# Order of the first loads in a two-layer attention and feed-forward kernel: value weights ahead of context tiles

**Profiler page.** One profiled execution on the slowest core, in us unless ns is written; L12 is line 12 of the kernel. 1 busy time (PEld: TensorE's weight loads), 2 busy tenths in 40 slices (PEclk: granted clock), 3 DMA queues, 4 the chain that ended last, 5 costly groups with the idle time before them and its releaser, 6 DMA issues.

```text
span 629.5 us, 9678 instructions
## 1 busy us (share of the span) xinstructions
PE 621.1 (99%) x3131; PEld 512.3 (81%) x3131; DVE 396.6 (63%) x805; ACT 340.5 (54%) x713; POOL 296.2 (47%) x262
## 2 busy tenths in 40 slices
PE   7999999999999999999999999999999999999997
PEld 5886887888888878888888888888888888888886
DVE  6984627677767476377367458547647736735854
ACT  4475333333333488467458458557646745844833
POOL 2440101212216178477378377466646737824721
PEclk9999999999999999999999999999999999999999
DMA  8303001422202220220201102022022020000201
GB/s 306 129 2 133 1 32 35 134 79 88 70 34 32 67 68 1 67 67 2 67 3 64 32 34 67 0 67 67 0 67 67 0 67 35 32 0 0 67 1 68
DMA packets 22332, 33.83 MB, mean 54 GB/s; under 512 B 5809, under 2 KB 6241, under 8 KB 22313
## 3 DMA queue, kind: packets, MB, share of 16 engines
q1 hardware_dynamic: 22016, 33.19, 16.4%
q10 hardware_dynamic: 296, 0.39, 0.2%
HBM read 32.53 MB, written 1.05 MB: 53 GB/s over the span
## 4 chain that ended last, share of the span: by engine, by line
PE 95%; DVE 2%; ACT 1%; DMA 1%; issue 0%; SPq 0%; ACTq 0%
PE bank L358 27%; PE bank L360 27%; PE bank L359 27%; PE bank L860 9%; PE bank L659 1%; DMA wv_raw<-in_L_xattn_Wkv_dram 1%; PE bank L670 1%; PE bank L648 1%; PE bank L604 1%; PE bank L681 1%; PE bank L569 0%; ACT prob L1292 0%; DVE wv_lo L1480 0%; DVE probT_lo L1727 0%; PE bank L933 0%; PE bank L595 0%
## 5 line engine op out<-in xcount | busy, mean ns | idle before, releaser
L510 POOL TENSOR_TENSOR prob<-prob,exp_inv 128x512 f32<-128x512 f32 x128 | 132.8, 1041 | 78.3 <-DVE exp_inv L1722 78.2
L1292 ACT ACTIVATE prob<-bank,neg_max 128x512 f32<-128x512 f32 x128 | 88.5, 692 | 48.5 <-DVE neg_max L1717 48.3
L1727 DVE TENSOR_TENSOR probT_lo<-bank,probT_hi 128x512 fp32r<-128x512 f32 x128 | 87.1, 686 | 39.0 <-ACT probT_hi L1301 39.0
L1301 ACT CAST probT_hi<-bank 128x512 fp32r<-128x512 f32 x128 | 73.5, 588 | 30.0 <-PE bank L860 29.5
L1717 DVE TENSOR_REDUCE neg_max<-bank 128x1 f32<-128x512 f32 x128 | 86.9, 683 | 0.0
L860 PEld LDWEIGHTS bank<-ident,prob 128*128 128x128 f32 x512 | 59.5, 140 | 10.4 <-POOL prob L510 1.0
L860 PE MATMUL bank<-ident,prob 128*128 128x128 f32 x512 | 66.9, 273 | 1.0 <-DVE probT_lo L1727 0.9
L1711 DVE SCALAR_TENSOR_TENSOR q_lo<-bank,bias_q,q_hi 128x512 fp32r<-128x512 f32 x32 | 24.0, 750 | 57.9 <-ACT q_hi L1277 57.9
L490 POOL TENSOR_TENSOR w_lo<-w_raw,w_hi 128x1024 fp32r<-128x1024 f32 x7 | 16.7, 2387 | 81.7 <-ACT w_hi L1237 81.7
L358 PE MATMUL bank<-k_hi,q_hi 128*128 128x512 f32 x128 | 54.1, 423 | 0.0
L1277 ACT ACTIVATE q_hi<-bank,bias_q 128x512 fp32r<-128x512 f32 x32 | 22.1, 689 | 58.1 <-PE bank L360 58.1
(11 more groups left out here) (219 smaller groups left out, 1392.7 us busy)
## 6 DMA issues: line engine op xcount, KB each, us to landing
wq_raw<-in_L_xattn_Wq_dram SPq DMA_DIRECT2D x32, 256.0 KB, 3.2
wo_raw<-in_L_xattn_Wo_dram SPq DMA_DIRECT2D x32, 256.0 KB, 3.0
w_raw<-in_L_ffn_w_dram SPq DMA_DIRECT2D x7, 512.0 KB, 3.5
w_raw<-in_L_ffn_w2t_dram SPq DMA_DIRECT2D x7, 512.0 KB, 3.6
wk_raw<-in_L_xattn_Wkv_dram SPq DMA_DIRECT2D x2, 1024.0 KB, 9.1
ctx_raw<-in_ctx_dram SPq DMA_DIRECT2D x2, 512.0 KB, 5.4
wv_raw<-in_L_xattn_Wkv_dram SPq DMA_DIRECT2D x2, 512.0 KB, 6.1
x<-in_x_dram SPq DMA_DIRECT2D x2, 512.0 KB, 8.6
```

The source lines that it names most:

```text
L510: nc.gpsimd.tensor_tensor(prob[:, u % 4, :], prob[:, u % 4, :], exp_inv[:, u:u + 1].to_broadcast([P, CTX]), ALU.mult).then_inc(prob_made, 1)
L1292: nc.scalar.activation(prob[:, u % 4, :], s_bank(u), ACT.Exp, bias=neg_max[:, u:u + 1], accum_out=exp_sum[:, u:u + 1]).then_inc(exp_made, 1)
L1301: nc.scalar.copy(probT[quad % 2][0][:, :, j * P:(j + 1) * P], bank[2 + u % 2][:, :].rearrange("p (m n) -> p m n", m=MT)).then_inc(pT_hi, 1)
L1727: nc.vector.tensor_tensor(probT[quad % 2][1][:, :, j * P:(j + 1) * P], bank[2 + u % 2][:, :].rearrange("p (m n) -> p m n", m=MT), probT[qu ...
```

**Starting point.**

| what | value |
| --- | --- |
| time, median of 3 runs | 631.86 us (631.72 to 631.89) |
| profiled execution, its own time | 631.33 us |
| its span | 629.5 us |
| TensorE (PE) busy | 621.1 us (99%) |
| VectorE (DVE) busy | 396.6 us (63%) |
| ScalarE (ACT) busy | 340.5 us (54%) |
| GpSimd (POOL) busy | 296.2 us (47%) |
| chain that ended last, by engine | PE 95%, DVE 2%, ACT 1%, DMA 1% |

**Reference program.**

```python
x = x + fake_quant(layernorm(x)) @ fake_quant(ctx)          # per batch
x = x + sparse_ffn(layernorm(x), c1_w, c2_w, w1, w2t)
x = x + cross_attention(layernorm(x), ctx, Wq, bq, Wkv, bkv, Wo, bo)
x = x + routed_lora(layernorm(x), route_w, A, Bw)

# in cross_attention (32 heads, 8 key and value heads of 128):
k_, v_ = jnp.split(ctx @ Wkv + bkv, 2, axis=-1)
```

**Patch.** The loads are issued in the order value weights rows 0 and 1, context tiles 0 and 1, value weights rows 2 and 3, where the order was context, weights, weights. ScalarE casts the first two row blocks before context tile 0 and the last two before context tile 1. VectorE subtracts in the same order and copies the scalars before context tile 0. Sizes and all other orders stay the same.

```diff
@@ SyncE
-            ctx_tiles(0)
             for half in range(2):
                 rows = slice(2 * half, 2 * half + 2)
+                if half == 1:
+                    ctx_tiles(0)
                 sp.dma_start(wv_raw[:, rows, :], wkv_cols[:, rows, NKV * HDIM:NKV * HDIM + 512]).then_inc(ld_wv[half], 16)
             ctx_tiles(1)
@@ ScalarE
+            value_weights_high(0, range(2))
             context_high(0)
-            value_weights_high(0, range(2))
+            value_weights_high(0, range(2, KD))
             context_high(1)
-            value_weights_high(0, range(2, KD))
             context_high(2)
@@ VectorE
-            context_low(0)
             value_weights_low(0)
             value_weights_low(1)
             dve.wait_ge(ld_scal, 64)
             nc.vector.tensor_copy(scal_rows[:, :], scal_in[:, 0:1].to_broadcast([4, P])).then_inc(scal_spread, 1)
-            context_low(1)
+            context_low(0)
             value_weights_low(2)
             value_weights_low(3)
+            context_low(1)
```

**Outcome.** Run time stayed within half a per cent, up by 0.35%.

| | before | after |
| --- | --- | --- |
| time, median of 7 runs each | 631.78 us (631.17 to 631.89) | 633.89 us (633.44 to 634.43) |
| span of the profiled execution | 629.5 us | 631.9 us |
| TensorE busy | 621.1 us | 621.8 us |

The ratio is 1.0035 with a 95% interval of 1.0026 to 1.0044: the change makes the kernel 2.1 us slower. TensorE's busy time rose by only 0.7 us, so the rest of the loss stands as idle time. That alone does not say what caused it; the experiments divide it.

The account below looks back on a forecast made before the run. TensorE, busy almost without a gap after twelve microseconds, sets the end. The context dependency delays the first projection 0.8 us; with the slow pace the delay is 1.5 us, all passed on: 633.3 us, range 632.4 to 634.1.

Parts of the forecast that it names:

- The dependency: First value projection: waits until context tile 0 is transposed and split, starts at 9.3, ends at 12.1, 0.8 us later.
- The pace: TensorE after idling: eight transposes 1.8 us, three unread matmuls 1.3 to 1.4; projection ends at 12.8, not 12.1.
- the forecast delay of 1.5: End of the first value projection: 12.8, 1.5 us later than before with dependency and slow pace, all passed to the end.
- A step that missed without cost: First load: the weights, equal in size to the context block that had been first, land at about 4.1 us.
- The early split of the weights: Before the first value projection: splitting the first weights early is finished long before it is needed; no size given.

**Why the prediction was right, and which term of it was too small.**

**What made the kernel slower.** The change puts the load of context tiles 0 and 1 second, so they arrive at 7.0 us instead of 4.1, and TensorE, which transposes them first, stands idle for 3.2 us. It then works for 4.5 us at half pace. The small transpose behind its first projection starts at 13.62 us instead of 11.29, and those 2.33 us reach the end of the kernel (span 2.4 us longer; medians 631.78 and 633.89 us). Nothing takes them back, since TensorE is busy 15.00 of 15.00 us from 15 to 30 us, and from 200 to 600 us it is busy 399 of 400 in both kernels.

**How the loss divides.** When the idle stretch was filled with unread matmuls and all else stayed as in the changed kernel, the time was 632.06 us beside 631.53 us for the kernel before (ratio 1.0008, interval 0.9999 to 1.0017), and the same transpose started at 12.04. So 1.58 of the 2.33 us are TensorE's pace and 0.75 the dependency on the context. The kernel before had slow transposes as well: the cast of the first context tile began 1.15 us after their start, against 0.69 in the filled kernel. It lost nothing by that, because its projection waited for the weights.

**The dependency was forecast right in size, in part by luck.** The prediction said that the projection cannot start before context tile 0 is transposed, cast and subtracted, that it then no longer waits for weights, and that 0.8 us remain. With the pace problem removed the projection began 1.45 us later than in the kernel before (9.06 against 7.61) and ran 0.70 us shorter up to the next work (2.98 against 3.68 us), which leaves 0.75. But two errors cancel in that. The prediction had the start at 9.3, with transposes as slow as those in the kernel before (1.15 us to the cast, where fast ones take 0.69), and the length at 2.8 us, where it was 2.98. It let the context land at 6.83; it landed at 6.95, and the transposes began at 7.00.

**The pace was forecast, but its term was mis-sized.** The prediction expected half pace for the transposes and for the three unread matmuls and the full pace for the twelve matmuls of the projection, which makes 0.7 us. The term measured 1.58. What it put at nothing was the slow pace inside the projection. Its second, third, fourth, fifth and sixth matmuls start at 10.47, 10.89, 11.32, 11.70 and 11.93 us, so at least the second and third took 0.42 to 0.43 us each and the fourth 0.38, and only then they took 0.23. With the first at 0.43 too (an estimate from this spacing, which puts its start at 10.04, beside the 10.0 of the prediction) that is 0.7 us more than twelve matmuls at full pace. Why the slow pace ended at about 11.5 us and not when the projection began is not shown.

**From the term to the time.** 633.3 us was forecast and 633.89 came out, inside the range of 632.4 to 634.1. The traces put the transpose behind the projection 0.8 us beyond the forecast delay of 1.5, the medians only 0.6: the profiled execution of the kernel before took 631.33 us, 0.45 less than its median, and that of the changed kernel 633.74, 0.15 less.

**A step that missed without cost.** The prediction let the first weights land at 4.1 us, like the context block that had been first. ScalarE waited for them until 5.37 us. The projection did not use them before 9.68.

**The early split of the weights bought next to nothing.** With the new load order alone, and the weights cast 3.4 us later, the kernel took 634.14 us, and the transpose behind the projection started at 13.88, 0.26 us after that of the whole change; the times of the two cannot be told apart. With the new lists of ScalarE and VectorE alone the kernel took 634.16 us: there the context had arrived at 4.1, but its cast stood behind that of the weights until 7.68, and TensorE ran the last six matmuls of the projection at half pace. The losses of the two halves don't add up, because each alone moves the low part of the first context tile to between 9.3 and 9.6 us, and that is what the projection waits for.

**The two paces.** In the changed kernel matmuls of 512 columns start 0.42 us apart in the slow stretch (10.47 to 10.89 us) and 0.23 us apart in the fast one. The Trainium skill, "TensorE: Matmul & The Clock Gate", Part 1, gives 426.7 ns from start to start for matmuls of 512 columns while the array is cold and 215.7 ns once warm. The traces agree with the first figure; the fast spacing measured here, 0.23 us, is a little longer than the second. The kernels here also start their first matmuls at the slow pace (the first four took 1.89 us). The same part says that the throttled state is the default and that activity releases it; the traces agree as far as that start goes. The length of the slow stretch differs between executions: behind the same work of TensorE, the three unread matmuls took 0.81 us in the kernel before and 1.49 in the kernel with the new lists alone. The same part warns that the length varies from run to run, and these two traces agree.

**What to carry to other kernels.**

When two loads compete for the first place, look at the chain of work behind each: here the context needed a transpose, a cast and a subtraction before a projection could use it, the weights only the last two, and the kernel that loaded the context first was 2.1 us faster. Ask too which engine the first load keeps busy. Here an idle stretch of 3.2 us near the start of TensorE's work cost more by the slow pace that followed (1.58 us) than the later data cost by themselves (0.75 us). Unread matmuls that end just before the data come took the 1.58 us back. Taking out the three unread matmuls behind the transposes, which seemed to stand in the way, gained nothing.

**What the runs showed of the hardware that was not expected.**

- The granted clock was recorded as 1.00 in every stretch of the changed kernel from 7 to 13 us (7 to 9, 9 to 11, 11 to 13), though the matmuls stood 0.42 us apart until about 11.5. It did read 0.50, which is 1.2 GHz, from 11 to 13 us in the kernel with the new lists alone, where the clock fell after it had been up. In these traces, at the start, the spacing of equal matmuls shows the pace and that column does not.
- Without the three unread matmuls the slow pace lasted to 13.9 us instead of about 11.5. That is one execution of each; since the length of the slow stretch also differs between executions, the missing work is a possible cause and not a shown one.
- The pace rose and fell at times that the work of the moment does not explain: with the new lists alone TensorE was slow up to 7.39 us, idle to 9.36, then ran six matmuls at about 0.23 us and the next six at 0.43.
- The first transfer was slower when it held the weights, whose 2 KB pieces lie 8 KB apart: the cast that waited for them started at 5.2 to 5.4 us in three kernels, against transposes at 4.13 for a context block of the same size. Between 2 and 4 us the DMA engines moved 217 GB/s in the changed kernel and 316 in the kernel before. Whether the layout is the reason was not tested.
